# A two-block transformer on one core: another interleaving of the same five lanes and MoE steps, with other PSUM banks

## The edit

Both strings are replaced; no instruction, operand, tile or transfer is added or removed, and the length and the number of steps of every lane are the same. The steps of different lanes are interleaved differently. The list before began with the step of lane 3 that transposes its context, then lane 1's, then lane 0's; it now begins with lane 0's, then 1's, then 2's. The first MoE step is step 253 of the list instead of 243 (counted from 0). Both lists end with 21 MoE steps. The loads' order on the DMA queue at the start stays: lane 0, 1, 2, 3, 4.

```
 ORDER = (
-    "3100042101301324012034130134103320040112014364261224310303066410310032410626642643024310210413130043"
-    "1204142044000021422013041020431410321414020114304120320024014021043241001230121040022103123020102431"
-    "2201203420301321010203201301201320131021102530541540520155405212502351254025240321150321251015021351"
-    "0351025034152343405212010534203052513105215503515021532401205323114020514243310215140250325520351230"
-    "1020512512454015335402511352015051234421125450211352305430105125121200513152401435214402150141022500"
-    "1215025410321025031420055525522054525215212550415254252551204521015510454225515502152502550125255121"
-    "0515521552105201502051105225515525525251152551515515515155521555525252555252552525555552552555555555"
+    "0001120231031404210230142103120420130213106413160664031046024031042064142660412314020412310023420142"
+    "1341044034101002430214041012410431104310230122013024210023401023033001220130322040320023103123021140"
+    "3210434212034310313210302014032012301013232410213302250052131203502415235013504110504120512132501510"
+    "3502135515254210150421115020350142350150255154115342055213451203210515250451231001531401103442510452"
+    "1540425143230052103250135402545511302352412525041523452053125104450211042521451240031422502555324152"
+    "2051032205555012542050152402015402510225012152021552512525520452502512555115020252105015520115525012"
+    "0151255105510501251210522512525515555551551512551251551552525155525225522555555525525255552555555555"
     "555555555555"
 )
 TAKEN = (
-    "0123456701234567012345670213465702143657021430567214035612740351627405312706534120765130472065173205"
...
+    "0123456701234567012345670124365701423567014236570142365702143657203146572031546721350467235067421305"
...
```

More of the change, by code:

```diff
@@ L118 @@
 TAKEN = (
-    "0123456701234567012345670213465702143657021430567214035612740351627405312706534120765130472065173205"
[L120 to L128, removed]
+    "0123456701234567012345670124365701423567014236570142365702143657203146572031546721350467235067421305"
+    "6472305162470325164703265472036547201356471203654701365470361245736012475316042753610543267154326154"
+    "3204615732046571325046751302467350724653170243651730264513720645372605437261075246310753214075312406"
+    "7531240657312465732416572340162574301627146302714653062713465713460527146705231647053176430172640315"
+    "7265420316570437106453210764321067542310674210674316072451076124075624507612450376412053761206513702"
+    "4635710246351036241032674105326714065324073625410735620173542607235462710354612730456713245617345061"
+    "7234061372540613470261435702143572143657412365740136257401462507461205346012574630572436107245314072"
+    "1540376254013762451367204536172453610274153027413026741352674013524671354260135472601347261534172650"
+    "4167254310762453106725310647205361742605134276013425671534265137420651637142607531246705123476051263"
+    "407521630175263407512346705213647025134760251374620531764250"
 )
```

## The computation

```
x = x + softmax(LN(x) ctx^T) ctx                       # A: cross attention, one head
x = x + attn16(LN(x); Wq,Wk,Wv mixed per batch entry   # B: 4 experts, top 2 of a gate on
               by softmax of the top-2 gate) Wo + bo   #    the mean over T, 16 heads of 8
x = x + attn16(rope(LN(x) Wq), rope(ctx Wk), ctx Wv) Wo  # C: cross attention
u = LN(x)                                              # D:
y = u + LN(causal attn16(u)) * g1 + b1
moe = sum_e top2(softmax)(y gate)_e * (relu(y W1_e + b1_e) W2_e + b2_e)   # 8 experts, FF 512
x = x + y + LN(moe) * g2 + b2
```

## The kernel as it stood

| | |
|---|---|
| time, two runs | 523.18 and 525.18 us |
| profiled execution: own time / span | 525.8 us / 524.0 us |
| PE (TensorE matmul) busy | 468.5 us, 89% |
| ACT busy | 369.8 us, 71% |
| DVE busy | 308.2 us, 59% |
| POOL busy | 159.0 us, 30% |
| mean granted TensorE clock | 0.973 of full speed |

### Its profile

How to read it: one execution, slowest core, us unless ns; L and a number is a source line. 1 busy time by engine, 2 the same in 40 slices (tenths; PEclk the granted TensorE clock), 3 DMA queues, 4 the chain that set the end, 5 groups by cost and what they waited for, 6 DMA issues and landing times.

```text
span 524.0 us, 18196 instructions
## 1 busy us (share of the span) xinstructions
PE 468.5 (89%) x7456; PEld 384.7 (73%) x7456; DVE 308.2 (59%) x941; ACT 369.8 (71%) x914; POOL 159.0 (30%) x399
## 2 busy tenths in 40 slices
PE   2886897777879999999999999999999999999893
PEld 2754565565546888788887787888889879989793
DVE  2459888918685857476867767674525662422221
ACT  3658556788877688978779787877776666575452
POOL 3762411122134102553523303250332061242302
PEclk9999688999997999999999999999999999999998
DMA  7900000000000000000000000000000000000000
GB/s 233 376 16 1 0 3 3 3 3 3 3 3 12 3 3 3 5 21 3 12 3 13 3 3 4 3 13 1 4 13 1 3 9 6 2 13 0 11 2 10
DMA packets 6776, 10.75 MB, mean 21 GB/s; under 512 B 464, under 2 KB 6056, under 8 KB 6312
## 3 DMA queue, kind: packets, MB, share of 16 engines
q1 hardware_dynamic: 6696, 9.60, 5.3%
HBM read 8.55 MB, written 1.05 MB: 18 GB/s over the span
## 4 chain that ended last, share of the span: by engine, by line
PE 71%; DVE 11%; ACT 9%; issue 4%; POOL 3%; SPq 1%; DMA 1%; POOLq 0%; DVEq 0%; ACTq 0%
PE bk L623 21%; PE bk L613 7%; PE bk L671 6%; PE bk L672 5%; PE bk L673 5%; ACT w1f L790 4%; DVE negmax L1015 4%; PE bk L599 3%; PE bk L592 2%; PE bk L569 2%; PE bk L470 2%; PE bk L532 2%; PE bk L483 2%; PE bk L585 1%; PE bk L518 1%
## 5 line engine op out<-in xcount | busy, mean ns | idle before, releaser
L623 PE MATMUL bk<-w2f,hT 128*128 128x128 f32 x1024 | 135.6, 276 | 1.6 <-ACT hT L816 1.6
L816 ACT ACTIVATE hT<-bk,pk 128x256 f32<-128x256 f32 x256 | 106.8, 476 | 42.1 <-PE bk L673 41.8
L623 PEld LDWEIGHTS bk<-w2f,hT 128*128 128x128 f32 x1024 | 124.1, 192 | 4.7 <-issue 1.7
L1015 DVE TENSOR_REDUCE negmax<-bk 128x4 f32<-128x512 f32 (+1 forms) x192 | 105.1, 611 | 15.4 <-PE bk L599 15.2
L790 ACT ACTIVATE w1f<-bk 128x512 f32<-128x512 f32 (+1 forms) x192 | 98.5, 601 | 20.2 <-PE bk L599 19.7
L946 DVE SCALAR_TENSOR_TENSOR acc<-bk,comb,acc 128x128 f32<-128x128 f32 x128 | 38.9, 346 | 78.3 <-PE bk L623 77.8
L671 PE MATMUL bk<-yhi,w1hi 128*128 128x256 f16 x256 | 70.2, 274 | 0.1
L673 PE MATMUL bk<-yhi,w1lo 128*128 128x256 f16 x256 | 69.8, 273 | 0.0
L672 PE MATMUL bk<-ylo,w1hi 128*128 128x256 f16 x256 | 69.8, 273 | 0.0
L613 PE MATMUL bk<-w1f,val 128*32 128x128 f32 (+1 forms) x1536 | 53.2, 281 | 4.8 <-ACT w1f L790 4.8
L1048 POOL TENSOR_SCALAR shift<-mv 128x2 f32<-128x2 f32 x40 | 9.8, 246 | 146.1 <-DVE mv L956 144.9
(11 more groups left out here) (150 smaller groups left out, 783.4 us busy)
## 6 DMA issues: line engine op xcount, KB each, us to landing
w1f<-in_w SPq DMA_DIRECT2D x1, 2048.0 KB, 15.3
w2f<-in_w SPq DMA_DIRECT2D x1, 2048.0 KB
pk<-in_pack SPq DMA_DIRECT2D x1, 1690.0 KB, 7.6
xin<-in_x SPq DMA_DIRECT2D x8, 128.0 KB, 2.7
out<-outb SPq DMA_DIRECT2D x8, 128.0 KB, 1.8
cin<-in_ctx SPq DMA_DIRECT2D x8, 77.0 KB
hf<-in_half SPq DMA_DIRECT2D x1, 416.0 KB, 10.8
rw<-in_rows SPq DMA_DIRECT2D x1, 320.0 KB, 8.8
```

What stands on the lines that cost most here:

```text
L623: last = mm(o[:, i * D:(i + 1) * D], hT[:, k % HRING, i * T:(i + 1) * T], w2f[:, k, :], start=c == 0 and i == 0, stop=c == CH - 1, skip_gr ...
L816: act.activation(hT[:, k % HRING, :], bank(g, st)[:, m * W:(m + 1) * W], ACT.Relu, bias=P("b1")[:, k:k + 1]).then_inc(s_relu, 1)
L1015: dve.tensor_reduce(negmax[s][:, i, NT * q:NT * (q + 1)], bank(g, st, q)[:, 0:NT * nk].rearrange("p (t k) -> p t k", t=NT), X_AXIS, ALU.ma ...
```

## Measured

The kernel now needs 3.3% less time.

The new order takes 507.81 us (median of 11 runs, 505.98 to 509.38); the kernel before, timed beside it, 525.39 us (median of 10). The ratio is 0.967 with a 95% interval of 0.9644 to 0.9696: 17.6 us faster.

A forecast was written before the change was run, and what follows sets the result against it. The prediction took PE, busy 468.5 of 524.0 us, to bound the kernel. It summed 524.2 - 2.5 (start) - 2.5 (clock) - 1 (stretches to 131 us) to about 518 us, between 509 and 525.5.

The forecast's parts named there:

- PE bounds the kernel from 200 us on: From 200 us to 458 us PE is busy almost without a gap; no reordering shortens that part at full clock.
- The start: First 26 us: with lane 0 first, work can begin about 3 us sooner; perhaps 2.5 us survive to the end.
- The clock's loss: Lowered clock over several windows, tail included: 13.9 us of clock time lost; the new mix returns a fifth, 2.5 us.
- The stretches to 131 us: Windows up to 131 us, PE idle 11.1, 8.7 and 13.2 us: the new mix may win 1 us there.
- third term: The last subtraction in the sum: 1 us from PE's idle time in the stretches to 131 us.
- The other side: Second clock dip (5 us) in the bound stretch, new bank waits of 3 to 4 us: about 533 us; slower by over 2%: 0.05.

## Looking back

### Why the prediction was right in its direction and wrong in its size

The kernel became 17.6 us faster (525.39 to 507.81 us). The main cause is the order of the steps ahead of the first MoE step: there PE idles 28.9 us instead of 40.1, the first MoE step starts at 156.2 us instead of 167.6, and 136 more matmuls are done by then. To separate order from banks, the banks of several orders were chosen anew by one rule. With such banks the old order took 532.4 us, the new list's first 249 steps (all but four of those ahead of the first MoE step) followed by the old rest took 517.2 us, 15.2 us less, and the whole new order 512.1 us, 20.3 us less. The old order with such banks ran at a lower clock; corrected for it (0.48 us for each us of clock time lost, as below) the two differences are about 12 and 17 us. So the new banks aren't the source of the gain, and some 12 of the 17 us lie in the first 249 steps.

- "PE bounds the kernel from 200 us on, so nothing comes from there": right. Behind the first MoE step PE idles 13.7 us instead of 15.4. What is shorter there by 5.0 us of busy time is work that had already been done.
- "The start gives about 3 us, of which 2.5 survive": right. The first transpose of normalised rows ends at 7.5 us instead of 10.8. The new opening alone took 523.1 us against 524.4, barely to be told from nothing, and 2 to 3 us less at the same clock; put back into the new list, the old opening cost 3.9 us (511.7 against 507.8). The start is thus worth 2 to 4 us.
- "The clock's loss is 13.9 us, and the new mix gives a fifth of it back, 2.5 us": the two profiled executions seem to agree (clock time lost 524.0 x 0.027 = 14.1 us against 505.9 x 0.021 = 10.6 us), but this isn't what made the kernel faster. Over 19 executions of the kernel before the granted clock was 0.963 to 0.986, and the time followed it: 0.48 us for each us of clock time lost (least squares). The median of these executions had 0.982 at 524.4 us, a higher clock than the new kernel's median of 0.979 at 507.8 us. At 0.982 to 0.983 the new kernel took 506.0 to 506.8 us and the kernel before mostly 524.1 to 524.5. With other banks the new order had one execution traced at the kernel before's clock of 0.973: PE was busy 467.8 us instead of 468.5 and idle 44.1 us instead of 55.5. The term is about zero for the clock that the column shows; how much of the time it was low varied from one execution of the same program to the next, so two dips fewer in one profile can't be put down to the order.
- The 13.9 us of the clock were also misread at both ends. Of them 2.0 us lie in the tail, where the clock falls only at 519.4 us, behind the last matmul (515.8 us), and cost nothing. And the column says 1.00 up to the first record of the clock, at 38.1 us before and at 30.8 us after, though the matmuls ran slowly until then (see the last section). That the clock rises 7.3 us sooner is worth an estimated 3.7 us at most (half speed for 7.3 us); no run separates it from the rest of the order's gain.
- "The stretches to 131 us also have PE idle 11.1, 8.7 and 13.2 us; the new mix may win 1 us": this is the step that failed. The rows held 33 us of idle time for PE ahead of 131 us, and the 1 us was picked without a reason from them. The gain beyond the start was about 14 us (17.6 less 3.9). In the two traces PE's idle time between 26 us and the first MoE step fell from 29.0 to 22.1 us, 6.9 us where 1 us had been put; behind that step it fell by another 1.7 us, and PE's busy time by 5.2 us. The latter goes with the clock: by the traces' records TensorE was at its lower level for 62.0 us ahead of the first MoE step in the one execution and for 47.9 us in the other. How the order made PE's idle time fall is not shown. PE, DVE and ACT were each short of full from 65 to 131 us (52.8, 47.2 and 47.4 us busy of 66), so they waited for one another in the order of the list, and that is what a list can change. The kernel before has DVE busy 12.25 us of 13 from 91 us on and then 2.63 of 13, with ACT at 11.07, and the new order 9.20 and 8.62; yet PE is busy 20.6 of these 26 us before and 20.4 after, so that stretch doesn't show that evening out the engines is what helped.
- The sum was therefore short by its third term. The other side (slower through a second dip of the clock and new bank waits) didn't come. But banks do cost time: the same old order with 827 or 846 of its bank uses elsewhere took 536.6 and 532.4 us.

What stays open: which moves within the first 249 steps carry the gain, and by what they shorten PE's waits; how much of it is the clock's sooner rise; and how much of the new list's rest would give without its front.

### What to carry to other kernels

Where engines walk one common list and none of them is full, take the idle time of the engine that will bind later from the windows ahead of the bound stretch, and set the forecast against that sum: here it was 40.1 us, and the new order took 11.2 us of it. Judge a reordering by when the bound stretch starts, how much of its work is done by then, and how long the engine idled up to there; the start of the stretch alone can mislead when the clock differs. An order and its PSUM banks have to be chosen together: the new front with banks that were asked for again as soon as they were read out took 523.4 us, with roomier ones 517.2 us, and banks chosen anew by either rule made the old order 12 and 7 us slower than those it came with. And compare kernels at the same granted clock: from 0.986 to 0.963 the time of one and the same program went from 522.8 to 528.9 us.

### What the runs showed of the hardware

The granted clock's column is 1.00 for the first 26 us, yet the matmuls ran slowly there. The same matmul, L470, between 28 and 36 us in before and then in after (count, busy us, mean ns, idle):

```profile
L470 PE MATMUL bk<-pk,qk 128*32 128x387 f32 x8 | 1.5, 854 | 0.0
```
```profile
L470 PE MATMUL bk<-pk,qk 128*32 128x387 f32 x24 | 3.0, 613 | 0.0
```

Its shortest duration is 486 ns in either kernel and its longest 855 or 856 ns. The clock's first record, a rise to full, lies at 38.1 us before and at 30.8 us after: until then TensorE ran at the lower of its two levels, 1.2 GHz, and then rose to 2.4 GHz. The Trainium skill says so too (TensorE: Matmul & The Clock Gate, the section on the HAM clock gate): the slow state is the default and activity releases it. The traces agree in so far as each of the nine begins at the lower level, and as PE has hardly a gap just ahead of the rise; these are windows ahead of it in before, in after and, with the old opening put back into the new list, ahead of the rise at 32.7 us:

```profile
34.00:38.00 4.00, 4.00 (x22) 1.53 (x21) 3.65 (x22) 1.57 (x7) 2.92 (x11) 1.00 0.08 24
```
```profile
26.00:30.80 4.80, 4.80 (x25) 2.20 (x25) 2.70 (x16) 3.63 (x11) 3.87 (x11) 1.00 0.16 41
```
```profile
28.00:32.70 4.70, 4.70 (x24) 2.06 (x24) 2.72 (x12) 2.29 (x9) 4.32 (x12) 1.00 0.03 8
```

How much PE worked at the start doesn't settle when the clock rises. With the new opening alone PE was busy 15.9 of the first 26 us and, as the rows below show, all but without a gap from 30 us on, yet the rise came at 40.8 us; with the old opening in the new list it was busy 15.7 of 26 us and the rise came at 32.7 us.

```profile
30.00:34.00 4.00, 4.00 (x24) 2.71 (x27) 3.79 (x16) 1.62 (x7) 1.55 (x7) 1.00 0.02 4
34.00:38.00 4.00, 3.91 (x20) 2.63 (x13) 1.88 (x13) 1.46 (x3) 2.87 (x9) 1.00 0.07 20
```

Handing work on to PE takes time beyond the instructions' durations. In the trace of before PE stood idle until ACT or DVE released it 61 times; its matmul began at most 0.26 us after the releasing instruction had ended, 0.145 us in the median. What a bank chosen anew costs beyond that isn't shown.
